# Attention queues reordered, and rows added in the output itself

### What is the reference?

```python
h = concat([cls, patches(x) @ W_emb + b_emb]) + pos      # 37 rows per sequence
h = concat([h, txt], axis=1)                             # (32, 114, 192)
n = layernorm(h)
q, k, v = split(n @ W_qkv + b_qkv)
h = h + softmax(q @ k.T / sqrt(192)) @ v
f = layernorm(h)
scores = sqrt(softplus(f @ gate_w))
top2 = top_k(scores + gate_bias, 2)                      # weights: the two scores, normalised
h = h + expert(f, w1s, w2s, w3s) + sum_of_top2(weight * expert(f, w1[e], w2[e], w3[e]))
# expert(f) = (silu(min(f @ w1, 10)) * clip(f @ w3, -10, 10)) @ w2
```

### What does the change do?

Attention: TensorE transposes the probabilities of g-1 ahead of the next group's input, and runs the contexts of g-1 right behind the scores of g, ahead of the routing transposes. ScalarE copies the transposed probabilities, and rounds the first weight unit, ahead of the input's copies. VectorE computes the second unit's scales behind the contexts. Output: acc is the output itself; the final copies and acc's zeroed padding rows are gone; the routed adds get a bounds check that drops padding rows, and the last shared add is cut to the rows that exist.

```diff
--- before.py
+++ after.py
@@ -67,7 +67,7 @@
     DX = D + DT
     xrows = nc.dram_tensor("xrows", [PS * BW, DX], F32).ap()
 
-    acc = nc.dram_tensor("acc", [PS * BW, D], F32).ap()
+    acc = out.rearrange("b t d -> (b t) d")
     JUNK = NTOK
     assert PS * BW - NTOK >= 128
 
@@ -287,7 +287,6 @@
         y_full, y_ready = sem("y_full"), sem("y_ready")
         acc_in, y_done = [sem("acc_in0"), sem("acc_in1")], sem("y_done")
         gidx_ready, sidx_ready, yscale_ready = sem("gidx_ready"), sem("sidx_ready"), sem("yscale_ready")
-        out_done = sem("out_done")
 
 
         UNITS = [(e, m) for e in [NE] + list(range(NE)) for m in range(3)]
@@ -317,10 +316,10 @@
         for g in range(NG + 3):
             if 0 <= g - 3 < NG:
                 TR += [("gate", g - 3)]
+            if 0 <= g - 1 < NG:
+                TR += [("p", g - 1)]
             if g + 1 < NG:
                 TR += [("xm", g + 1), ("xt", g + 1)]
-            if 0 <= g - 1 < NG:
-                TR += [("p", g - 1)]
             if 0 <= g - 2 < NG:
                 TR += [("sm", g - 2), ("st", g - 2)]
         TRNO = {u: n for n, u in enumerate(TR)}
@@ -333,10 +332,10 @@
         for g in range(NG + 1):
             if g < NG:
                 VC += [("v", g, 0), ("v", g, 1)]
-                VC += [("b", u) for m in range(2) for u in unit_at(g, m)]
+                VC += [("b", u) for u in unit_at(g, 0)]
             if g >= 1:
                 VC += [("c", g - 1, 0), ("c", g - 1, 1)]
-            VC += [("b", u) for u in unit_at(g, 2)]
+            VC += [("b", u) for m in (1, 2) for u in unit_at(g, m)]
         VC += [("r",)]
         VCNO = {u: n for n, u in enumerate(VC)}
 
@@ -362,7 +361,7 @@
 
             return ((0, first), (1, second)) if is_mixed(c) else ((0, whole),)
         UNROLL = 4
-        ZERO_DMAS = 3 * -(-(PS * BW - NTOK) // 128)
+        ZERO_DMAS = 2 * -(-(PS * BW - NTOK) // 128)
         NPT = 2 * KC * 2
         WQ_DMAS = 10
 
@@ -437,7 +436,6 @@
                 n = min(128, PS * BW - at)
                 sp.dma_start(xrows[at:at + n, 0:D], zrow[0:n, :]).then_inc(zero_out, 16)
                 sp.dma_start(xrows[at:at + n, D:DX], zrow[0:n, 0:DT]).then_inc(zero_out, 16)
-                sp.dma_start(acc[at:at + n, :], zrow[0:n, :]).then_inc(zero_out, 16)
             sp.wait_ge(const_ready, 11)
             fill = TABLE_ROWS // TABLE_FILLS
             for k in range(TABLE_FILLS):
@@ -484,15 +482,7 @@
             for c in range(PA + PR + 1, NPOS):
                 load_rows(c)
 
-            rows_of_out = out.rearrange("b t d -> (b t) d")
-            sp.wait_ge(y_done, 32 * (PA + PR))
-            n = min(NTOK, PA * BW)
-            sp.dma_start(rows_of_out[0:n, :], acc[0:n, :]).then_inc(out_done, 16)
-            for c in range(PA + PR, NPOS):
-                sp.wait_ge(y_done, 32 * (c + 1))
-                first, last = (c - PR) * BW, min((c - PR + 1) * BW, NTOK)
-                sp.dma_start(rows_of_out[first:last, :], acc[first:last, :]).then_inc(out_done, 16)
-            sp.wait_ge(out_done, 16 * (PB + 1))
+            sp.wait_ge(y_done, 32 * NPOS)
 
         def patches_apart(eng, copy, f, c):
 
@@ -607,8 +597,12 @@
                 if c >= 1:
                     pool.wait_ge(y_done, 32 * c)
                 at = (c - (PR if c >= PA else 0)) * BW
-                pool.dma_start(acc[at:at + BW, :].rearrange("(s p) d -> p s d", s=SUB), ysb[:, c % 2, :, :],
-                               accum_op=ALU.add).then_inc(y_done, 32)
+                if at + BW <= NTOK:
+                    pool.dma_start(acc[at:at + BW, :].rearrange("(s p) d -> p s d", s=SUB), ysb[:, c % 2, :, :],
+                                   accum_op=ALU.add).then_inc(y_done, 32)
+                else:
+                    assert NTOK - at <= 128
+                    pool.dma_start(acc[at:NTOK, :], ysb[0:NTOK - at, c % 2, 0, :], accum_op=ALU.add).then_inc(y_done, 32)
 
             def add_routed(c, i=0):
                 q = c % 2
@@ -624,7 +618,8 @@
                         pool.wait_ge(sidx_ready, c - PA + 1 + 2 * i)
                     pool.wait_ge(y_done, 32 * c + 16 * u + 64 * i)
                     pool.indirect_dma_start(out=acc, out_offset=IO(sidx[:, SUB * q + u:SUB * q + u + 1], 0),
-                                            in_=ysb[:, q, u, :], in_offset=None, compute_op=ALU.add
+                                            in_=ysb[:, q, u, :], in_offset=None, compute_op=ALU.add,
+                                            bounds_check=NTOK - 1, oob_is_err=False
                                             ).then_inc(y_done, 16)
 
             def gather_rows(c, i=0):
@@ -800,16 +795,17 @@
                     unit_sq(u)
                 for u in unit_at(g - 1, 2):
                     unit_hi(u)
-                if g + 1 < NG:
-                    xn_evac(g + 1)
-                for u in unit_at(g, 1):
-                    unit_sq(u)
-                    unit_hi(u - 1)
                 if 1 <= g <= NG:
                     bank = use_ready(act, "p", g - 1)
                     if g >= 2:
                         act.wait_ge(vc_full, VCNO["c", g - 2, 1] + 1)
                     act.activation(probT[0:T, :], banks[0:T, bank, 0:G * T], ACT.Copy).then_inc(tr_free, 1)
+                for u in unit_at(g, 0):
+                    unit_hi(u)
+                if g + 1 < NG:
+                    xn_evac(g + 1)
+                for u in unit_at(g, 1):
+                    unit_sq(u)
                 if g < NG:
                     act.wait_ge(max_ready, g + 1)
                     for s in range(G):
@@ -1036,11 +1032,11 @@
                             pe.matmul(dst, xh[:, 1, c0:c0 + T], v_tl, start=False, stop=False)
                             mm = pe.matmul(dst, xl[:, 1, c0:c0 + T], v_tl, start=False, stop=True)
                         mm.then_inc(vc_full, 1)
-                if g + 1 < NG:
-                    xn_transposes(g + 1)
                 if 1 <= g <= NG:
                     pe.wait_ge(exp_done, G * g)
                     transposes("p", g - 1, lambda s: prob[0:T, s * T:(s + 1) * T], T)
+                if g + 1 < NG:
+                    xn_transposes(g + 1)
                 for u in unit_at(g, 0):
                     norm(u, 1)
                 if g < NG:
@@ -1053,12 +1049,6 @@
                         mm = pe.matmul(banks[0:T, 4, cols], tq[0:DT + 1, 1, cols], xnT[0:DT + 1, 1, cols],
                                        start=False, stop=True)
                     mm.then_inc(s_full, 1)
-                if 2 <= g < NG + 2:
-                    pe.wait_ge(xs_ready, g - 1)
-                    transposes("sm", g - 2, lambda s: xs[0:T, g % 2, s, 0:DM], DM)
-                    transposes("st", g - 2, lambda s: xs[0:T, g % 2, s, DM:D], DT)
-                for u in unit_at(g, 1):
-                    norm(u, 1)
                 if 1 <= g <= NG:
                     pe.wait_ge(tr_free, TRNO["p", g - 1] + 1)
                     for a in range(2):
@@ -1068,6 +1058,12 @@
                             mm = pe.matmul(banks[0:T, bank, s * D:(s + 1) * D], probT[0:T, b * T:(b + 1) * T],
                                            v[0:T, (g - 1) % 2, b, :], start=True, stop=True)
                         mm.then_inc(vc_full, 1)
+                if 2 <= g < NG + 2:
+                    pe.wait_ge(xs_ready, g - 1)
+                    transposes("sm", g - 2, lambda s: xs[0:T, g % 2, s, 0:DM], DM)
+                    transposes("st", g - 2, lambda s: xs[0:T, g % 2, s, DM:D], DT)
+                for u in unit_at(g, 1):
+                    norm(u, 1)
 
 
             def rank(bank):
@@ -1572,8 +1568,6 @@
                     dve.wait_ge(s_full, g + 1)
                     dve.tensor_reduce(negmax[0:T, :], banks[0:T, 4, 0:G * T].rearrange("p (s k) -> p s k", s=G),
                                       axis=AX.X, op=ALU.max, negate=True).then_inc(max_ready, 1)
-                for u in unit_at(g, 1):
-                    scales(u, 1)
                 if 1 <= g <= NG:
                     dve.wait_ge(exp_done, G * g)
                     r = G * ((g - 1) % 2)
@@ -1589,6 +1583,8 @@
                         last.then_inc(vc_free, 1)
                     dve.wait_ge(vc_free, n + 1)
                     group_stats(g - 1, mv2, mv2_ready)
+                for u in unit_at(g, 1):
+                    scales(u, 1)
                 if g == 6:
                     dve.wait_ge(tr_free, TRNO["gate", 3] + 1)
                     magnitudes(0)
```

### What does the profiler show before the change?

How to read it: one execution, slowest core, us unless ns; L and a number is a source line. 1 busy time by engine, 2 the same in 40 slices (tenths; PEclk the granted TensorE clock), 3 DMA queues, 4 the chain that set the end, 5 groups by cost and what they waited for, 6 DMA issues and landing times. The chain is left out here.

```text
span 838.9 us, 18102 instructions
## 1 busy us (share of the span) xinstructions
PE 685.1 (82%) x5948; PEld 602.3 (72%) x5949; DVE 527.9 (63%) x1088; ACT 398.3 (47%) x702; POOL 403.4 (48%) x398
## 2 busy tenths in 40 slices
PE   2893667778864478799969999999999999999893
PEld 2781556666654366689958989898888888887793
DVE  2346556566568589777736767776666666666572
ACT  2234566676751133355524555555554455545452
POOL 3014444443320368885754455555555555545321
PEclk9987566777765599999979999999999999999997
DMA  9913335444431211233413222222222222222215
GB/s 229 209 52 90 87 80 144 143 143 143 143 105 47 70 27 23 24 47 44 50 18 58 33 45 44 40 42 44 44 44 44 43 41 42 44 44 46 47 16 157
DMA packets 50721, 59.42 MB, mean 71 GB/s; under 512 B 7627, under 2 KB 43287, under 8 KB 50615
## 3 DMA queue, kind: packets, MB, share of 16 engines
q1 hardware_dynamic: 32135, 40.78, 17.7%
q0 software_dynamic: 18544, 18.08, 14.8%
HBM read 41.43 MB, written 19.24 MB: 72 GB/s over the span
## 5 line engine op out<-in xcount | busy, mean ns | idle before, releaser
L1120 PE MATMUL banks<-arena,W 128*128 128x256 f16 (+1 forms) x612 | 164.3, 269 | 22.6 <-DVE arena L1641 13.7
L1672 DVE SCALAR_TENSOR_TENSOR arena<-arena,bscale 128x512 f16<-128x512 f32 (+1 forms) x141 | 98.9, 708 | 130.2 <-ACT arena L867 127.2
L626 POOL DMA_INDIRECT acc<-arena x64 | 110.6, 1729 | 114.3 <-DMA acc<-arena 81.7
L867 ACT ACTIVATE arena<-arena,bscale 128x512 f16<-128x512 f32 (+1 forms) x153 | 103.8, 686 | 128.4 <-DVE arena L1659 128.3
L1123 PE MATMUL banks<-arena,W 128*128 128x256 f16 (+1 forms) x612 | 164.1, 268 | 0.0
L1122 PE MATMUL banks<-arena,W 128*128 128x256 f16 (+1 forms) x612 | 164.0, 268 | 0.0
L1121 PE MATMUL banks<-arena,W 128*128 128x256 f16 (+1 forms) x612 | 163.4, 267 | 0.0
L1124 PE MATMUL banks<-arena,W 128*128 128x256 f16 (+1 forms) x612 | 163.4, 267 | 0.0
L856 ACT ACTIVATE arena<-banks,bscale 128x512 f32<-128x512 f32 (+1 forms) x153 | 98.5, 652 | 119.7 <-PE banks L1124 119.6
L1140 PE MATMUL banks<-W,arena 128*128 (+1 forms) x564 | 140.2, 249 | 10.6 <-POOL arena L603 9.1
L1142 PE MATMUL banks<-W,arena 128*128 (+1 forms) x564 | 140.1, 248 | 0.0
(11 more groups left out here) (255 smaller groups left out, 1223.4 us busy)
## 6 DMA issues: line engine op xcount, KB each, us to landing
arena<-in_L_ffn_w SPq DMA_DIRECT2D x16, 384.0 KB, 3.3
arena<-in_L_ffn_w SPq DMA_DIRECT2D x32, 192.0 KB, 4.0
arena<-in_L_ffn_w SPq DMA_DIRECT2D x8, 576.0 KB, 5.5
arena<-xrows SPq DMA_DIRECT2D x14, 256.0 KB, 3.5
W<-in_x SPq DMA_DIRECT2D x6, 576.0 KB, 9.2
acc<-arena POOLq DMA_DIRECT2D x15, 192.0 KB, 5.7
out<-acc SPq DMA_DIRECT2D x1, 2496.0 KB, 10.1
xrows<-arena SPq DMA_DIRECT2D x8, 308.0 KB
```

The source lines that it names most:

```text
L626: pool.indirect_dma_start(out=acc, out_offset=IO(sidx[:, SUB * q + u:SUB * q + u + 1], 0), in_=ysb[:, q, u, :], in_offset=None, compute_op ...
L867: last = act.activation(cols(hhi[:, r, :]), cols(act_h[:, n_of(c, r) % 2, :]), ACT.Copy, scale=bscale[:, 3, scale_at(c, i, u)])
L1120: pe.matmul(dst, hi, xT[:, q, 0, cols], start=True, stop=False)
L1672: last = dve.scalar_tensor_tensor(cols(hlo[:, r, :]), cols(act_h[:, q, :]), bscale[:, 3, p], cols(hhi[:, r, :]), ALU.mult, ALU.subtract)
```

### What were the times without the change?

| what | value |
|---|---|
| median of 3 runs | 844.45 us (842.81 to 846.81) |
| the profiled execution's own time | 840.94 us, span 838.9 us |
| busy share: PE, DVE, ACT, POOL | 82%, 63%, 47%, 48% |
| attention stage, one group (start of the contexts to the next start) | 157.89 to 179.04 us |
| stretch 245 to 290 us: PE busy, DVE busy | 20.70 us, 34.44 us |
| feed-forward, stretch 380 to 425 us: PE busy, granted clock | 45.00 us, 1.00 |
| last matmul starts | 827.34 us |
| last evacuation on ScalarE, from; length | 827.62 us; 0.73 us |
| last add of rows issued by POOL | 832.62 us |
| copies of acc to the output issued by SP | 821.12 us, then two from 832.09 to 836.9 us |

### Faster or slower?

Faster: a run takes 1.5% less time than it did.

| | before | after |
|---|---|---|
| median of the runs | 843.72 us (842.81 to 846.81, 4 runs) | 831.53 us (828.72 to 834.88, 4 runs) |
| ratio, 95% interval | | 0.9851 [0.9806, 0.9896] |
| span of the profiled execution | 838.9 us | 829.8 us |
| first and last up-projection matmul start | 290.3 and 822.3 us | 282.9 and 818.4 us |
| from the last of them to the end of the span | 16.6 us | 11.4 us |

The kernel is 12.2 us faster by the medians. In the two profiled executions (9.1 us apart), 7.4 us come from what lies ahead of the feed-forward part and 5.2 us from the end; the stretch between the first and the last up-projection matmul is 3.5 us longer (535.5 against 532.0 us).

The account below looks back on a forecast made before the run. The prediction took a ring of waits, no full engine, to bound each 21.15 us attention group. From 844.45 us it took 10 us for attention and 6.5 us at the end: 828 us, range 816 to 839.

Parts of the forecast that it names:

- The ring through GpSimd: Attention stage: rounding, GpSimd's weight remainder, buffer, next load, square, norm; remainder starts near 176.8 instead of 178.65, closing about 1.9 us sooner.
- That taking the contexts out from behind ScalarE's weight work helps: Attention stage: TensorE idles 1.52 us for the probabilities' copy, then runs 2.90 us of contexts before the next group.
- TensorE's own queue gets shorter by more, so it doesn't bind: Attention stage: TensorE's queue shortens by more than the buffer ring's about 1.9 us, so it does not limit the group.
- Seven groups at up to 1.9 us, taken as 10 us: Attention stage: seven groups give 13 us at most, the last ones less for VectorE's routing work; 10 us taken.
- The end, 6.5 us: End of span: without the copy the last add is input-bound at 828.35, lands some 3.8 us later; 6.5 us less.
- The rival, bounded adds that hold TensorE: Routed adds: bounds-checked adds take some 2 us longer apiece, their chain of 64 holds TensorE; about 856 us; slower 0.07.

### Why the prediction came close, and which of its steps failed

The prediction was 828 us (816 to 839); 831.53 us were measured, 12.2 us less than before where 16.5 were forecast. The main cause of the measured outcome is one move in ScalarE's queue, the rounding of each expert's first weight unit (its high f16 part) ahead of the input's copies, together with the output part of the change, in which the copy to the output is gone from the end. With the output part alone the kernel took 0.9921 [0.9894, 0.9947] of the time before; with that rounding moved as well and nothing else, 0.9806 [0.9747, 0.9864], and the first up-projection matmul, with which the feed-forward part begins, started at 281.9 us instead of 290.6 (282.9 after the whole change). The other way round the evidence is weaker: with the whole change but the rounding put back the kernel took 0.9879 [0.9823, 0.9935], which overlaps the 0.9851 [0.9806, 0.9896] of the whole change, and the first up-projection matmul started at 287.3 us, 4.4 us later than after the change.

**The ring through GpSimd: right, but not alone.** The prediction said that GpSimd's weight remainder (the low f16 part) waits for the rounding, that its end frees the buffer for the next weight load, and that the change starts it about 1.9 us sooner in a group. It started 5.4 us behind the scores before and 3.5 after, 1.9 us sooner. GpSimd's wait for the rounding over the attention stage was 27.6 us with the output part alone and 11.2 after the whole change. But with the rounding put back, and GpSimd's wait at 28.2 us again, the keys of the fourth group still started 6.5 us sooner than with the output part alone (130.2 against 136.7 us).

**That taking the contexts out from behind ScalarE's weight work helps: early, and mostly lost again.** TensorE's wait of 1.52 us before the contexts did go, and the contexts took 1.47 us at a granted clock of 1.00 instead of 2.90 us at 0.50. In the profiled executions the keys of the fourth group started at 136.7 us with the output part alone, at 134.0 us with the rounding moved as well, at 130.2 us with the contexts moved and the rounding in its old place, and at 128.7 us with both. The first up-projection matmul followed at 290.6, 281.9, 287.3 and 282.9 us: 3.3 us of the contexts' gain were left with the old rounding, and none with the new. The timed runs agree as far as they can tell: the kernel in which only the rounding had moved was no slower than the whole change (0.9806 [0.9747, 0.9864] against 0.9851 [0.9806, 0.9896]). The time that TensorE no longer waited there it waited elsewhere.

**"TensorE's own queue gets shorter by more, so it doesn't bind": this step failed.** A second ring closed at nearly the old period: SyncE's six row stores ahead of the third unit's load, the square of that unit, the rounding of the second, the copy of the routing transposes, TensorE's gate matmuls and norm, VectorE's remainder, the second unit's load. With the contexts done early TensorE stood 2.3 to 3.8 us, and in one group 5.35 us, before the gate, and its granted clock behind that 5.35 us wait was 0.50 where it had been 1.00; the gate took 2.9 to 3.8 us to its norm instead of 2.26. So the groups from the fourth on took 20.8 to 21.1 us, and one 23.2, instead of the 19 that the ring through GpSimd alone would have allowed (an estimate: 21.15 less 1.9). With the third unit's load moved ahead of the stores, 18.0 to 19.6 us a group and 818.71 us were measured; with TensorE kept busy ahead of the gate by 11 useless matmuls, the gate took 3.28 us in the first group (behind a wait of 3.66 us that the fill left) and 2.34 to 2.35 us in the next three, these groups 22.9, 20.5, 19.8 and 21.0 us, and the kernel 826.46 us (ratios to the kernel before 0.9659 [0.9621, 0.9698] and 0.9747 [0.9711, 0.9783], against the 0.9851 of the change). The load's place in that ring is shown by both time and period; that the slowed gate is a leg of it rests on the time and on the three groups in which the gate got shorter.

The Trainium skill, page "TensorE: Matmul & The Clock Gate", section "Part 1: The HAM clock gate", says that "the default state is throttled, and activity releases the throttle". The trace agrees: 1.00 before the idle time, 0.50 behind it, and 0.95 from 174 to 181 us, over the fill and the gate, where the idle time was filled.

**Seven groups at up to 1.9 us, taken as 10 us: mis-sized, and near in part by luck.** The profiled attention stage gave 7.4 us, but not by seven steps of 1.9 us: 6.6 us came in one group (from the second group's keys to the third's it took 18.4 us instead of 24.9), and 0.4 us from the fifth group to the seventh. TensorE began the keys 0.9 us sooner in the second group, 7.5 in the third, 9.9 in the fourth, 11.4 in the seventh, and 8.8 in the eighth; most of the gain was made before TensorE first waited at the gate, in the fourth group's pass, and 4.0 us of it were lost again from the seventh group to the feed-forward part. Of these, 2.6 us go with the group of 23.2 us, in which TensorE's wait before the gate was the 5.35 us; why its load came so late there, and where the rest went, stays open. Whether VectorE's routing work, for which the prediction expected less from the last groups, took part in it is not shown.

**The end, 6.5 us: mis-sized, mechanism right.** From the last up-projection matmul to the end of the span it took 16.6 us before and 11.4 us after, 5.2 us less. The next to last add landed in 4.09 us instead of 10.14, better than the 5.7 us counted on, and the last add waited only for its own input, as forecast. But the span ended 5.0 us behind that add's issue, where 3.8 us had been counted for its landing. No run took away the copy alone: the output part also gives the adds another target and makes the last add smaller.

**The rival, bounded adds that hold TensorE: did not come.** The feed-forward stretch was 3.5 us longer in the profile after than in the profile before, but it was 535.6 us with the attention part alone, whose adds are the old, unbounded ones, against 535.5 us after. Nor did an indirect add take longer to issue: GpSimd spent 1.68 us on one after and 1.73 us before. The last two of them landed in 3.68 and 3.62 us after, in 3.76 and 3.31 us before, not 2 us later. The profile before was an execution faster than all the timed ones, which hid part of the gain between the two profiles.

### What carries over to other kernels?

In a loop where each engine's queue is written by hand, the period is a ring of waits through several queues: look for the one wait that several followers share (here a rounding for which GpSimd stood 27.6 us), and move that ahead, before moving work on the engine that looks stalled. Then follow the next ring to its end before multiplying the gain by the number of passes: a queue that only issues DMAs can be a leg of it, and loads that others wait for belong ahead of stores that nobody waits for. A bulk copy at the end cost twice here, by its own time and by what happened to the transfer beside it (10.14 us to landing with the copy, 4.09 without).

### What was not expected of the hardware?

Eleven useless matmuls (2.24 us in a group) made the kernel faster than the change, by some 9 us by the ratios and by 4.4 us up to the first up-projection matmul in the profiled executions; the gate behind them ran its pairs in 0.29 us instead of 0.48. The clock did not fall equally soon behind every wait: in the kernel with the load moved ahead, two waits of 2.48 us before the gate were followed, the one by a granted clock of 0.88 for 0.95 us, the other by 1.00 for 1.74 us, and both by 0.50 from there to the end of the gate.

VectorE's normalising of the next group's input, four instructions, took 1.22 us before (370 ns each) and 3.75 us after (996 ns each):

```profile
L1258 DVE TENSOR_SCALAR W<-h,arena 114x192 f32<-114x192 f32 x4 | 3.8, 996 | 0.0
L546 POOL TENSOR_TENSOR W<-arena,W 128x768 f16<-128x768 f32 x1 | 1.5, 1543 | 0.1
L548 POOL TENSOR_TENSOR W<-arena,W 64x768 f16<-64x768 f32 x1 | 1.5, 1542 | 0.1
```

These are groups by line of the kernel after in the 3.9 us from 171.2 us. The change had moved GpSimd's remainder (L546, L548) beside it, and GpSimd's instructions kept their 1.54 us. The Trainium skill, page "SBUF — State Buffer", section "Who interferes with whom", says that VectorE in a mode that uses two ports and GpSimd contend for one shared pair of ports, which whoever issues first holds for the whole instruction while the other waits. The slower VectorE fits that; no run here shows which mode these instructions ran in. It cost nothing visible: VectorE waited 2.69 us for TensorE's norm shortly after.
